# Routing's choices moved into the last shared window with layer norms, and attention's last products moved ahead of two routing tiles

**Profiler page.** One profiled execution on the slowest core, in us unless ns is written; L12 is line 12 of the kernel. 1 busy time (PEld: TensorE's weight loads), 2 busy tenths in 40 slices (PEclk: granted clock), 3 DMA queues, 4 the chain that ended last, 5 costly groups with the idle time before them and its releaser, 6 DMA issues. The chain is left out here.

```text
span 1873.6 us, 34971 instructions
## 1 busy us (share of the span) xinstructions
PE 1786.2 (95%) x10509; PEld 1555.1 (83%) x10509; DVE 1303.9 (70%) x2680; ACT 1027.5 (55%) x2238; POOL 578.8 (31%) x910
## 2 busy tenths in 40 slices
PE   6999799999999999999999978999969999999997
PEld 4777588888888888888888867898859999999996
DVE  4999577776777777777777765445267777777773
ACT  3455356555565555565565564232156666666673
POOL 2556411111111111111111113112735555544543
PEclk9999899999999999999999988999989999999999
DMA  4455423122123123123122137762968888888883
GB/s 135 125 166 165 135 79 95 62 80 94 55 87 94 55 87 94 53 89 94 51 91 94 51 101 155 224 186 54 201 203 235 233 237 241 240 241 232 233 234 70
DMA packets 206705, 255.28 MB, mean 136 GB/s; under 512 B 44864, under 2 KB 162816, under 8 KB 206656
## 3 DMA queue, kind: packets, MB, share of 16 engines
q1 hardware_dynamic: 187024, 209.93, 37.2%
q0 software_dynamic: 19632, 44.75, 11.4%
HBM read 189.49 MB, written 53.06 MB: 129 GB/s over the span
## 5 line engine op out<-in xcount | busy, mean ns | idle before, releaser
L673 POOL TENSOR_TENSOR rs<-var,aminus_half 128x4 f32<-128x4 f32 (+2 forms) x128 | 137.8, 1077 | 750.8 <-DVE var L754 750.8
L2197 PE MATMUL egu_ps<-ext_hi,ew 128*128 128x256 f32 x1680 | 299.3, 281 | 6.2 <-DVE ext_lo L2264 5.4
L912 PE MATMUL proj_ps<-aw,hn 128*128 (+3 forms) x1128 | 292.9, 399 | 3.5 <-DVE aw L1199 3.5
L912 PE MATMUL proj_ps<-aw,o_t 128*128 (+3 forms) x1152 | 289.5, 400 | 1.4 <-DVE h_sb L1121 1.4
L2197 PEld LDWEIGHTS egu_ps<-ext_hi,ew 128*128 128x128 f32 x1680 | 256.7, 189 | 18.6 <-issue 14.2
L912 PEld LDWEIGHTS proj_ps<-aw,o_t 128*128 128x128 f32 (+1 forms) x1152 | 207.9, 185 | 48.7 <-issue 1.9
L912 PEld LDWEIGHTS proj_ps<-aw,hn 128*112 128x112 f32 (+1 forms) x1128 | 199.3, 185 | 44.9 <-issue 4.5
L2197 PE MATMUL egu_ps<-ext_lo,ew 128*128 128x256 f32 x840 | 234.8, 280 | 0.0
L2249 DVE TENSOR_TENSOR ew<-eraw,ew 128x896 fp32r<-128x896 f32 x120 | 131.1, 1093 | 70.0 <-ACT ew L2136 70.0
L2197 PEld LDWEIGHTS egu_ps<-ext_lo,ew 128*128 128x128 f32 x840 | 158.4, 189 | 0.0
L912 PE MATMUL kv_ps<-aw,hn 128*128 (+1 forms) x1128 | 154.4, 282 | 0.0
(11 more groups left out here) (227 smaller groups left out, 3990.4 us busy)
## 6 DMA issues: line engine op xcount, KB each, us to landing
hn<-normed_t SPq DMA_DIRECT2D x32, 1472.0 KB, 7.3
eraw<-in_L_ffn_w SPq DMA_DIRECT2D x120, 224.0 KB, 2.4
eraw<-in_L_ffn_w SPq DMA_DIRECT2D x120, 192.0 KB, 4.8
eraw<-in_L_ffn_w SPq DMA_DIRECT2D x90, 256.0 KB, 5.0
sxt<-normed_t SPq DMA_DIRECT2D x8, 1472.0 KB, 7.7
normed_t<-ht POOLq DMA_DIRECT2D x16, 512.0 KB, 4.6
normed_t<-fht SPq DMA_DIRECT2D x16, 512.0 KB, 4.3
xin<-in_x SPq DMA_DIRECT2D x16, 460.0 KB
```

Source lines behind the costliest of these rows:

```text
L673: pool.tensor_tensor(rs[0:R, s, 0:n], var[0:R, s, 0:n], minus_half[0:R, 0:n], ALU.pow).then_inc(rs_ready, 1)
L912: mm = pe.matmul(out, lhs, rhs, start=start and n == 0, stop=stop and n == len(pairs) - 1)
L2197: mm = pe.matmul(gu_ps[:, m, k, :], lhs, rhs[:, i, c, :], start=c == 0 and q == 0, stop=c == KC - 1 and q == 2)
```

**Starting point.**

| | before |
|---|---|
| median of three runs | 1872.73 us |
| profiled execution, its own time | 1875.21 us |
| span of the profile | 1873.6 us |
| TensorE busy (matmul) | 1786.2 us, 95% |
| VectorE busy | 1303.9 us, 70% |
| ScalarE busy | 1027.5 us, 55% |
| GpSimd busy | 578.8 us, 31% |
| mean granted TensorE clock | 0.98 |

**Reference program.**

```python
h = tok(x)                                     # patches -> layer norm -> W -> layer norm
h = h + attention(layernorm(h))                # 16 heads, 4 key heads, 23 tokens in a sequence
xf = layernorm(h)                              # (2944, 512)
scores = softmax(xf @ gate_w)                  # 8 experts
_, sel = top_k(scores + expert_bias, 2)
top = take_along_axis(scores, sel, axis=1)
# tokens sorted by expert; each row times its score, then the expert's three weights
routed_out = (silu(r @ w1[e]) * (r @ w3[e])) @ w2[e]
out = (silu(xf @ sw1) * (xf @ sw3)) @ sw2      # the shared expert, for all tokens
out = out.at[token_idx].add(routed_out)
h = h + out
```

**Change tried.** In attention's last step, ScalarE's `guess_reciprocals(3)` comes before the third routing tile, TensorE's `denominators(3)` and `attended(2)` before the third and `attended(3)` before the fourth routing step, and VectorE's `divide(2)`, `residual(3)` and `reciprocals(3)` before the third; the gate's low part is made one step sooner. In "route and share", softmax, biased scores and both choices are made in steps 3 to 5 of the last unit, that is among the pieces of window 3; counts come before the pieces of window 4, TensorE's ranks behind its first piece, the blocks' starts and the slots between its pieces. GpSimd's scatters wait for the slots alone, no longer for the list of the blocks' experts.

```diff
 # attention's last step, ScalarE
                 if front:
                     turned_high(0)
-                else:
+                if rear:
+                    guess_reciprocals(3)
+                if not front:
                     ahead(act, 3)
-                if rear:
-                    guess_reciprocals(3)
 # TensorE
-                else:
-                    ahead(pe, 3)
                 if rear:
                     denominators(3)
                     attended(2)
...
                 else:
+                    ahead(pe, 3)
+                if rear:
+                    attended(3)
+                if not front:
                     ahead(pe, 4)
                 if rear:
-                    attended(3)
                     output(0)
 # VectorE
-                else:
-                    ahead(dve, 3)
                 if rear:
                     divide(2)
                     residual(3)
                     reciprocals(3)
+                if not front:
+                    ahead(dve, 3)
...
 # ahead_vector: the gate's low part
-            if n == 3:
+            if n == 2:
                 dve.wait_ge(gate_hi_done, 1)
 # GpSimd, ahead of the scatters
-            pool.wait_ge(slots_ready, 4)
+            pool.wait_ge(slots_ready, 2)
 # ScalarE: the exponent of softmax, before after shared_steps
+                if known(u) and u == UNITS and i == LOGITS - 1:
+                    act.wait_ge(centred, 1)
+                    act.activation(scores[:], work[:], ACT.Exp).then_inc(exp_done, 1)
...
 # TensorE
                 for m in range(MC):
                     gate_and_up(v, m)
+                    if v == SHARED and m == 0:
+                        count_ranks()
                 for j in range(TPW):
                     down(v, j)
-                    if v == SHARED and j == 0:
-                        count_ranks()
 # VectorE: the same instructions, now functions, in this order
+            def with_routing(u, i, v):
+                last = known(u) and u == UNITS
+                step(u, i, v, softmax if last and i == LOGITS - 1 else None)
+                if last and i == LOGITS - 1:
+                    biased_scores()
+                if last and i >= LOGITS:
+                    choose(i - LOGITS)
+            shared_steps(dve, with_routing)
+
+            add(SHARED - 1, 1)
+            add(SHARED - 1, 2)
+            count_choices(1)
+            count_choices(2)
...
+            hidden_parts(SHARED, 0)
+            block_starts()
+            hidden_parts(SHARED, 1)
+            choice_slots()
             hidden_parts(SHARED, 2)
+            block_experts()
             hidden_parts(SHARED, 3)
+            for j in range(TPW):
+                add(SHARED, j)
```

More of the change, by code:

```diff
@@ L872, in step @@
                     turned_high(0)
-                else:
-                    ahead(act, 3)
                 if rear:
                     guess_reciprocals(3)
+                if not front:
+                    ahead(act, 3)
                 if front:
@@ L1627, in on_scalar @@
             shared_steps(act, step)
-            act.wait_ge(centred, 1)
-            act.activation(scores[:], work[:], ACT.Exp).then_inc(exp_done, 1)
             for v in range(SHARED, WIN):
@@ L1763, in add, with step @@
                 dve.tensor_tensor(tile, y_ps[0:R, j % 2, :], tile, ALU.add).then_inc(h_added, 1)
-            def step(u, i, v):
+            def step(u, i, v, logits_complete=None):
                 m = i - 1
@@ L1773, in step @@
                         .then_inc(logits_ready, 1)
+                if logits_complete:
+                    logits_complete()
                 if v is not None and i == 0 and not (known(v) and v == 0):
@@ L1824, in on_vector @@
             dve.wait_ge(*attention["h_added"])
[L1825 to L1830, removed]
             done = 0
@@ L1843, in then, with softmax, biased_scores, choose @@
                 dve.wait_ge(routed, done)
[L1845 to L1861, removed]
+            def softmax():
+                dve.wait_ge(logits_ready, TILES)
+                dve.wait_ge(consts_in, 32)
+                dve.wait_ge(consts, 14 + EXPERTS + LIMITS + BLOCKS)
+                then(dve.tensor_reduce(best[:], logits[:], AX.X, ALU.max))
+                dve.tensor_tensor(work[:], logits[:], over_experts(best[:]), ALU.subtract).then_inc(centred, 1)
+            def biased_scores():
+                dve.wait_ge(exp_done, 1)
+                then(dve.tensor_reduce(best[:], scores[:], AX.X, ALU.add))
+                then(dve.reciprocal(slot_f[:], best[:]))
+                then(dve.tensor_tensor(scores[:], scores[:], over_experts(slot_f[:]), ALU.mult))
+                then(dve.tensor_tensor(work[:], scores[:], over_tiles(bias_row[:]), ALU.add))
+            def choose(k):
                 then(dve.tensor_reduce(best[:], work[:], AX.X, ALU.max))
@@ L1869, in on_vector, with count_choices @@
                 then(dve.tensor_tensor(chosen[k][:], chosen[k][:], over_experts(valid[:]), ALU.mult))
+            def count_choices(part):
+                if part == 1:
+                    then(dve.tensor_tensor(key[:], chosen[0][:], chosen[1][:], ALU.add))
+                    dve.tensor_copy(both[:], key[:]).then_inc(counts_ready, 1)
+                    then(dve.tensor_reduce(counts[:], key[:].rearrange("p t e -> p e t"), AX.X, ALU.add))
+                    dve.tensor_copy(per_row[:], counts[:]).then_inc(counts_ready, 1)
+                    return
+                for k in range(2):
+                    then(dve.tensor_tensor(work[:], chosen[k][:], scores[:], ALU.mult))
+                    then(dve.tensor_reduce(payload[:, :, k, 1].bitcast(F32), work[:], AX.X, ALU.add))
@@ new lines, in block_starts @@
+            def block_starts():
+                dve.wait_ge(ranks_done, 1)
+                dve.wait_ge(counts_done, 1)
+                then(dve.tensor_copy(counts[:], counts_ps))
+                wide = [P, EXPERTS, LIMITS]
+                then(dve.tensor_tensor(over[:], counts[:].unsqueeze(2).broadcast_to(wide),
+                                       limits[:].unsqueeze(1).broadcast_to(wide), ALU.is_gt))
+                then(dve.tensor_reduce(blocks[:], over[:], AX.X, ALU.add))
+                then(dve.tensor_copy(upto[:], blocks[:]))
+                for n in range(1, EXPERTS):
+                    then(dve.tensor_tensor(upto[:, n:n + 1], upto[:, n - 1:n], blocks[:, n:n + 1], ALU.add))
+                then(dve.tensor_tensor(start[:], upto[:], blocks[:], ALU.subtract))
+                then(dve.tensor_scalar(start[:], start[:], float(SLOTS), None, ALU.mult))
@@ new lines, in choice_slots @@
+            def choice_slots():
+                then(dve.tensor_tensor(rank[:], ranks_ps,
+                                       over_tiles(start[:]), ALU.add))
+                for k in range(2):
+                    then(dve.tensor_tensor(work[:], chosen[k][:], rank[:], ALU.mult))
+                    then(dve.tensor_reduce(slot_f[:], work[:], AX.X, ALU.add))
+                    dve.tensor_copy(slots[:, k, :], slot_f[:]).then_inc(slots_ready, 1)
+                    dve.wait_ge(slots_ready, k + 1)
@@ new lines, in block_experts @@
+            def block_experts():
+                wide = [P, BLOCKS, EXPERTS]
+                then(dve.tensor_tensor(passed[:], block_no[:].unsqueeze(2).broadcast_to(wide),
+                                       upto[:].unsqueeze(1).broadcast_to(wide), ALU.is_ge))
+                then(dve.tensor_reduce(expert_f[:], passed[:], AX.X, ALU.add))
+                dve.tensor_scalar(expert_of[:], expert_f[0:1, :], float(EXPERTS - 1), None, ALU.min).then_inc(slots_ready, 1)
+                dve.tensor_scalar(turnstile[:, 0:1], turnstile[:, 0:1], 1.0, None, ALU.mult).then_inc(slots_ready, 1)
@@ L1870, in on_vector, with hidden_parts @@
+            def hidden_parts(v, m):
+                multiply(v, m)
+                hidden_low(v, m)
+            hidden_parts(SHARED, 0)
+            block_starts()
+            hidden_parts(SHARED, 1)
+            choice_slots()
             hidden_parts(SHARED, 2)
-            then(dve.tensor_tensor(key[:], chosen[0][:], chosen[1][:], ALU.add))
-            dve.tensor_copy(both[:], key[:]).then_inc(counts_ready, 1)
-            then(dve.tensor_reduce(counts[:], key[:].rearrange("p t e -> p e t"), AX.X, ALU.add))
@@ L1874, in on_vector @@
-            dve.tensor_copy(per_row[:], counts[:]).then_inc(counts_ready, 1)
+            block_experts()
             hidden_parts(SHARED, 3)
[L1876 to L1907, removed]
@@ L1909, in on_vector @@
-            add(SHARED, 1)
-            add(SHARED, 2)
+            for j in range(TPW):
+                add(SHARED, j)
             for v in range(SHARED + 1, WIN):
```

**Predicted.** The prediction took two stretches as not bound by TensorE's own work: the experts' start, behind routing and scatters, and attention's tail. It summed 1872.7 - 9 - 5 to about 1859 us, between 1850 and 1868.

**Effect.** New time over old: 0.9949, so faster.

| | before | after |
|---|---|---|
| median of nine runs | 1869.84 us | 1862.01 us |
| lowest and highest | 1867.75 to 1875.04 us | 1857.2 to 1865.58 us |
| profiled execution, its own time | 1875.21 us | 1861.33 us |
| span of the profile | 1873.6 us | 1859.4 us |
| TensorE busy | 1786.2 us, 95% | 1786.3 us, 96% |

The ratio after to before is 0.9949 with a 95% interval of 0.9937 to 0.996, that is 9.5 us faster, between 7.5 and 11.8; the difference of the medians is 7.8 us. The two spans differ by 14.2 us, more than that, because the profiled execution of before was slower than each of its nine timed runs. So sums are taken from the timed runs, and the traces are read for where the time lies.

The account below looks back on a forecast made before the run.

Parts of the forecast that it names:

- 12 us sooner: Start of the experts: the choices can begin near 1263 instead of 1275.42, some 12 us sooner.
- 10 us at the scatters: Start of the experts: waits for pieces leave an estimated 10 us of the choices' gain at the scatters.
- that moves the first expert product by as much: Start of the experts: the scatters' gain reaches the first expert product unless its weights arrive late; counted as 9 us.
- late weights: Start of the experts: the first expert's weights, loaded behind the output stores, may arrive too late; no separate chance given.
- the hold-up of TensorE at 1 or 2 us: Windows 3 and 4: VectorE's routing work between pieces may delay TensorE by 1 or 2 us, mostly hidden before the gather.
- The step on attention's tail: Attention's tail: low part sooner, denominators and attended products ahead, against TensorE's 5.4 us wait; counted as 5 us.
- The strongest way to the other side: Windows 3 and 4 held up some 7 us, late weights keeping the first expert product behind: 1880 us; slower had chance 0.06.

Follow-up runs that it names:

- the routing's part alone: Kernel before with only the earlier softmax, choices, ranks, starts and slots, and scatters released by the slots; 1863.77 us, ratio 0.9962.
- attention's part alone: Kernel before with only the reordering in attention's last step and the gate's low part one step sooner; 1865.22 us, ratio 0.9975.

**Why the prediction was right in its mechanisms and too large in its sum.**

The forecast was 1859 us, with a range of 1850 to 1868 us; 1862 us was measured. The gain was put at 14 us and measured as 9.5 us (7.5 to 11.8) by the ratio, 7.8 us by the medians. That the time came within 3 us of the forecast is in part luck: the forecast counted from the median of three runs, 1872.73 us, and nine runs gave 1869.84 us; from there the same 14 us would have given 1855.8 us, 6.2 us below the measured time. Whether the kernel is faster by over 0.5%, to which the forecast gave a chance of 0.72, stays open: the ratio gives 0.51%, the interval 0.40 to 0.63%.

The main cause is the earlier start of the 48 scatters that write the routing's table. With softmax and choices among the pieces of window 3 and the slots among those of window 4, that part alone made the kernel 0.38% faster (1863.8 us, ratio 0.9962). Where the scatters of the full change were held back to about their old place, the kernel went back to 0.9992 of before. The forecast's steps "12 us sooner" for the choices and "10 us at the scatters" were right: in the trace of the routing's part alone the first choice comes 12.0 us and the first scatter 11.3 us sooner, counted from an instruction in attention that the change doesn't touch.

The step that was too large is "that moves the first expert product by as much", counted as 9 us. In that trace the first expert product came 8.8 us sooner, but the time of that part alone fell by 7.1 us (4.5 to 9.7), and with attention's part beside it the whole gained 9.5 us and not 14. Besides the scatters the forecast named late weights as the one thing that could stand in the way. The most that could be won there, TensorE's wait of 13.9 us for the gathered rows, it read from one trace; the same wait was 10.3 us with the change in attention's last step alone and 10.0 us with the scatters held back. And two other things stood in the way.

First, the transfers behind the scatters did not keep their duration. In the changed kernel the last scatters drain while the first expert's weights load, with the DMA engines at a share of 1.06. From the last scatter to the first gather it took 13.8 us; with that load put behind the scatters it took 7.0 us, at a share of 0.02. It was 11.3 us in the trace of the kernel before, where the share was 0.67 while the last scatter drained, and 7.6 us with attention's part alone, where it was 0.25. GpSimd issues the scatters and SyncE the loads, and the loads still held the scatters up. The Trainium skill states in "DMA: Bandwidth & Descriptors", section "Issuing engines are not separate DMA queues", that transfers issued by different engines run on the same 16 DMA engines and interleave. The two traces agree, with 13.8 against 7.0 us.

Second, and this set the limit, the experts' start met another bound. Measured from the start of the last shared product to the first expert product, the gap was 19.0 us before (15.4 us in the trace of attention's part alone, which has the old routing), 10.0 us with the change and with the routing's part alone, and 8.7 us with a quarter of the scatters left out, which gained nothing in time. With the weights' load put behind the scatters, which made the way from the last scatter to the gather 6.8 us shorter, it was 8.8 us. Behind the last shared product VectorE still adds, clears and splits a part of the expert's weights before it can scale the gathered rows. So after the change only 1.3 us were left to win by any earlier table.

The step that put the hold-up of TensorE at 1 or 2 us, most of it hidden, was right in size. From window 3's start to window 4's it is 25.8 us after and 24.3 us before, so 1.5 us, of which window 4 gives back 0.3 us. With the gap at 10.0 us against a floor of 8.7 us there is little left to hide it: the end of the shared windows now stands 1.3 us from the path. Counted from window 3's start, with this hold-up in it, the first expert product comes 7.7 us sooner than in the trace before and 4.1 us sooner than in that of attention's part alone; the routing's part alone measured 7.1 us (4.5 to 9.7).

The step on attention's tail, 5 us, held in time: that part alone measured 4.7 us (2.6 to 6.9). It came about otherwise than by the loss of a wait of 5.4 us alone. The wait went, a new one of 2.9 us for the low part of the last probabilities came, and 1.5 us of waits for logits went too, 4.0 us net; at the first shared product the trace of that part alone shows 3.1 us. Where the rest of the 4.7 us comes from, or whether it is noise, is not shown. That all of it would be lost in the loads of the shared windows is ruled out by the time.

At the experts' start TensorE's clock makes no difference. After TensorE has stood idle the granted clock is at 0.50, the lower of its two levels (1.2 GHz), just ahead of the first expert product in both traces; the first 84 expert products took 11.15 us before and 11.56 us after, and from the first of them to the end it is 495.8 and 495.7 us.

The strongest way to the other side, late weights and a hold-up of 7 us, did not come about: the hold-up was 1.2 us, and with the weights' load begun 9.0 us nearer to the last shared product than in the changed kernel the first expert product still followed that product after 8.8 us.

**What to carry to other kernels.**

Before a chain is shortened, look for the second chain that ends at the same place, and take the difference of the two as the most that can be won: here the gap between the last shared product and the first expert product, 19.0 us (15.4 us in another trace), did not fall below the 8.7 us that VectorE's work behind that product set, even with a quarter of the scatters left out. A transfer that is moved forward lands among other transfers; its old duration is no forecast for the new place (13.8 us from the last scatter to the gather beside the weights' load, 7.0 us without it). A wait read from one trace is one draw: the 13.9 us that were to be won were 10.3 and 10.0 us in two other traces. And a wait taken away at the head of a queue shows the next wait behind it, so count the net.

**What the runs showed of the hardware.**

A scatter of one entry for each of up to 128 rows occupies GpSimd for some 1.3 us in all, mostly 0.96 us and 0.30 us until the next: from the first to the last of the 48 it takes 60.7 us after the change and 61.0 us before, although each writes at most 128 entries of 8 bytes, and starting them sooner didn't change their pace.

The last scatter's transfer went with what else the DMA engines carried. It took some 3.0 us at a DMA share of 0.02 (weights' load behind the scatters), 4.5 us at 0.25 (attention's part alone), 5.5 us at 0.42 (scatters held back), 8.0 us at 0.67 (before), and 8.4 us at 1.03 (routing's part alone) and 1.06 (the whole change). Of these only the first and the last differ in the weights' load alone.

The load of window 1 of the shared expert differs from execution to execution of the same instructions: TensorE waited 0.2 us for it in the profiled run of the change and 4.9 us in that with fewer scatters, which is the same up to there. A single trace can so be some 5 us off, as much as the smaller part of this change is worth.
